# First transposed scores of each attention issued ahead of two projection blocks and the fifth step's maximum scores

### What is the reference?

```python
q = (x @ Wq + bq); k = (x @ Wk + bk); v = (x @ Wv + bv)        # 16 heads of q, 4 groups of k and v
scores = einsum('bgjtd,bgsd->bgjts', q, k) * D ** -0.5
scores = where(causal, scores, -inf)
out = einsum('bgjts,bgsd->bgjtd', softmax(scores), v)
x = x + out                    # the second layer: out @ Wo + bo
```

### Which lines change?

On TensorE the second and third projection block of the second token half and the maximum scores of the fifth step move from ahead of the loop to behind the first transposed scores. On ScalarE the high parts of these two blocks move behind the first two exponentials. VectorE's order is not touched. Both attentions are changed.

```diff
@@ ScalarE
                 replicated(l, range(NREP))
                 qkv_high(l, 1, 0)
                 neg_max(l, 0)
-                for i in range(1, 3):
-                    qkv_high(l, 1, i)
...
                 for n in range(B * G // 2):
                     on_all_queries(2 * n)
+                    if n == 0:
+                        for i in range(1, 3):
+                            qkv_high(l, 1, i)
                     replicated(l, REP_IN_STEPS.get((n, "late"), ()))
@@ TensorE
                 qkv(l, 1, 0)
                 transposed_max(0)
-                qkv(l, 1, 1)
-                scores_late(4)
-                qkv(l, 1, 2)
                 pe.wait_ge(sem("hot"), 5 * (l + 1))
                 for n in range(B * G // 2):
                     scores_all_queries(2 * n)
                     if n == 0:
+                        qkv(l, 1, 1)
+                        scores_late(4)
+                        qkv(l, 1, 2)
                         pe.wait_ge(sem("qkv_lo"), 6 * l + 6)
```

### What did one profiled run look like?

One profiled execution on the slowest core, in us unless ns is written; L12 is line 12 of the kernel. 1 busy time (PEld: TensorE's weight loads), 2 busy tenths in 40 slices (PEclk: granted clock), 3 DMA queues, 4 the chain that ended last, 5 costly groups with the idle time before them and its releaser, 6 DMA issues. The chain is left out here.

```text
span 729.4 us, 10749 instructions
## 1 busy us (share of the span) xinstructions
PE 653.3 (90%) x3873; PEld 474.2 (65%) x3873; DVE 380.9 (52%) x860; ACT 276.3 (38%) x489; POOL 205.5 (28%) x241
## 2 busy tenths in 40 slices
PE   1999977999989999999982999989899999799994
PEld 1756645778856666666651756667578887588873
DVE  8556753753343333333326555857944446944444
ACT  3556555334312121212113566654653333233331
POOL 7013450257201212121227023560212322123220
PEclk9999999999999999999996999999899999999998
DMA  2600019473321121212116000010102121021200
GB/s 80 220 1 2 2 61 415 170 285 113 129 80 30 37 38 30 45 30 44 22 23 216 1 1 3 23 45 0 44 1 88 43 84 48 0 87 43 73 0 30
DMA packets 20594, 48.94 MB, mean 67 GB/s; under 512 B 2368, under 2 KB 13504, under 8 KB 20544
## 3 DMA queue, kind: packets, MB, share of 16 engines
q1 hardware_dynamic: 16464, 43.11, 17.1%
q0 software_dynamic: 4080, 5.15, 4.1%
HBM read 37.82 MB, written 10.43 MB: 66 GB/s over the span
## 5 line engine op out<-in xcount | busy, mean ns | idle before, releaser
L384 POOL TENSOR_TENSOR W1L<-W1R,W1H 128x1024 fp32r<-128x1024 f32 (+1 forms) x28 | 52.2, 1867 | 145.3 <-ACT W1H L520 145.3
L1710 PE MATMUL PB<-WE,XGT 128*128 x184 | 84.5, 603 | 0.4 <-issue 0.4
L493 POOL DMA_INDIRECT total<-RY,out_row x23 | 36.0, 1565 | 155.8 <-DVE RY L1169 155.8
L886 DVE TENSOR_REDUCE MX<-PB 128x2 f32<-128x512 f32 (+1 forms) x96 | 60.6, 683 | 35.8 <-PE PB L1411 35.6
L718 ACT ACTIVATE RHT<-PB 128x512 f32<-128x512 f32 x23 | 13.7, 597 | 141.9 <-PE PB L1753 141.9
L615 ACT ACTIVATE P<-PB 128x512 f32<-128x512 f32 x96 | 52.1, 595 | 23.7 <-PE PB L1488 19.7
L520 ACT ACTIVATE XKh<-XK 128x512 fp32r<-128x512 f32 x42 | 26.6, 633 | 82.7 <-DVE XK L1262 81.4
L1254 DVE TENSOR_TENSOR XM<-SK,PB 128x512 f32<-128x512 f32 x28 | 19.2, 686 | 72.1 <-PE PB L1318 38.3
L1710 PEld LDWEIGHTS PB<-WE,XGT 128*128 128x128 f32 x184 | 34.0, 194 | 34.8 <-issue 34.7
L1760 PE MATMUL PB<-WE,RHT 128*128 x230 | 55.7, 389 | 0.8 <-ACT RHT L718 0.8
L1760 PEld LDWEIGHTS PB<-WE,RHT 128*128 128x128 f32 x230 | 41.8, 190 | 12.5 <-issue 7.7
(11 more groups left out here) (269 smaller groups left out, 1585.2 us busy)
## 6 DMA issues: line engine op xcount, KB each, us to landing
WE<-in_we SPq DMA_DIRECT2D x16, 960.0 KB, 7.7
W1R<-in_w SPq DMA_DIRECT2D x14, 768.0 KB, 4.4
WR<-in_w SPq DMA_DIRECT2D x10, 384.0 KB, 3.5
slots<-empty SPq DMA_DIRECT2D x1, 2990.0 KB, 11.8
XG<-slots SPq DMA_DIRECT2D x23, 130.0 KB, 2.1
X<-in_x SPq DMA_DIRECT2D x4, 256.0 KB, 4.5
total<-X SPq DMA_DIRECT2D x1, 1024.0 KB, 4.7
X<-total SPq DMA_DIRECT2D x4, 256.0 KB, 3.6
```

Source lines behind the costliest of these rows:

```text
L384: g.tensor_tensor(dst, src, f32(hi), ALU.subtract).then_inc(sem(then), 1)
L493: g.indirect_dma_start(out=total0, out_offset=bass.IndirectOffsetOnAxis(ap=out_row[:, i % 4:i % 4 + 1], axis=0), in_=RY[:, i % 2, :], in_o ...
L886: v.tensor_reduce(out_(slot), bank_view(PB[A_BANKS[(2 * unit + slot) % 4]][:]), axis=AX.X, op=ALU.max)\
L1710: last = mm(PB[3 * (j % 2) + n][:], XGT[:, j % 2, kt, :], cols_of(ev, kt * WGU + n * 512, 512), start=kt == 0, stop=kt == KT - 1)
```

### How long did it take before?

| | before |
|---|---|
| median of 3 runs | 730.73 us (728.76 to 731.89) |
| the profiled execution's own time | 731.6 us |
| its span | 729.4 us |
| TensorE matmul (PE) busy | 653.3 us (90%) |
| TensorE weight load (PEld) busy | 474.2 us (65%) |
| VectorE (DVE) busy | 380.9 us (52%) |
| ScalarE (ACT) busy | 276.3 us (38%) |
| GpSimd (POOL) busy | 205.5 us (28%) |
| mean granted TensorE clock | 0.979 |

### What was expected?

The prediction took TensorE to set the pace around the change. To 730.73 us it added 4.4 us, about 2.2 us (1.5 + 0.73) of lost cover per attention, and took nothing off: 735.1 us, range 732.2 to 737.0.

### What happened to the run time?

New time over old: 1.0096, so slower.

| | before | after |
|---|---|---|
| median | 730.67 us (8 runs, 728.5 to 733.79) | 738.22 us (8 runs, 735.14 to 740.09) |
| the profiled execution's own time | 731.6 us | 737.23 us |
| its span | 729.4 us | 735.0 us |
| PE busy | 653.3 us | 655.7 us |
| mean granted clock of the profiled execution | 0.979 | 0.974 |

The ratio of the runs is 1.0096 with a 95% interval of 1.0071 to 1.0122: 7.0 us slower, 5.2 to 8.9 (the medians lie 7.6 us apart). The forecast was 735.1 us with a range up to 737.0 us, so the direction was right and the size too small. Measured again beside other kernels the ratio was 1.0091, 1.0067 to 1.0114.

The account below looks back on a forecast made before the run.

Parts of the forecast that it names:

- two waits lose their cover: Around the transposed scores in each attention, TensorE idles for NM and the third block's low half: about 2.2 us, together 4.4.
- 1.5 + 0.73: Per attention: about 1.5 us idle for NM, plus 0.73 us of the low half's 1.63 us that transposed scores had covered.
- ScalarE's earlier start buys nothing: First exponentials leave ScalarE earlier, but it follows TensorE before the later waits, so the gain is spent: nothing taken off.
- The later waits that the forecast looked at: In the first attention TensorE later waits 0.8 us for P and 0.7 us for QS; claimed not to shrink.
- the sum: Whole kernel: 730.73 us before plus 4.4 us of new TensorE waits in two attentions gives 735.1 us.
- The range: Whole kernel's time: 732.2 to 737.0 us around 735.1 us; slower by over 0.5% had chance 0.70.
- rival of the forecast: Earlier ScalarE removes both later waits in each attention, 3.0 us, ending at 732.1 us; chance of within 0.5%: 0.28.

### Why was the prediction too low?

The forecast was 735.1 us, 4.4 us more than before; measured were 7.0 us more (5.2 to 8.9), and 6.2 us by the means of all runs. In short: about 4 us are two waits of TensorE per attention that lost their cover, and about 2.2 us are a lower granted clock, which the forecast left out.

- **That nothing is removed and two waits lose their cover: right, and the main cause.** TensorE, which otherwise runs almost without a pause around the change, waited 1.51 us for the negated maxima in each attention, where a projection block had stood, and 1.57 us instead of 0.90 us for the low half of the third block. That is 2.18 us in each attention and 4.36 us in both; forecast were 1.5 + 0.73 and 4.4 us. Runs show it too: at one and the same granted clock the changed kernel is 4.0 us (+- 0.4) slower than before, and with only the first attention changed 1.9 us (+- 0.4).
- **That ScalarE's earlier start buys nothing, so nothing was taken off: nearly right.** The later waits that the forecast looked at did stay, at 0.8 us for exponentials and 0.7 us for queries. But in the second attention ScalarE's 1.28 us load of the exponentials' table moved into a wait, and a group of scores that had taken 0.84 us took 0.51 us; 0.34 us came back there. The forecast did not see it. With it the new waits are 4.0 us net.
- **The step that failed: the sum priced the new waits by their length alone, at a clock that was taken to stay as it was.** The changed kernel's granted clock is 0.9735 in the mean of 14 runs against 0.9772 in 37 of before, which is 39.1 against 33.3 us at 1.2 GHz. By the slope of time on clock over all runs, 595 us for a whole unit, that is 2.2 us, and 4.0 + 2.2 is the 6.2 us between the means. In one trace of the changed kernel TensorE waited 1.57 us up to 427.49 us, and 2.1 us later its clock fell from 2.4 to 1.2 GHz for 6.8 us, which cost 3.0 us: more than the 2.18 us by which the attention's two waits had grown. The other three such waits in the two traces of this kernel had no fall behind them, so it is a chance and not a fixed price.
- **What brings the clock down** was tested with spare matmuls in the waits. With the wait for the low half filled the mean clock was 0.9769 and the kernel at 735.8 us, 4.4 us over before, which is the sum forecast. With only the wait for the maxima filled it stayed at 0.9740 and 737.6 us. The kernel before, made late by nine spare matmuls in each attention but given no idle time, kept 0.9767. That points to idle time and not to being late, and most likely to the second wait. It is not settled: these differences are two to three standard errors, and with both waits filled the clock was 0.9755, only halfway back.
- **The range** ended at 737.0 us. It reached 1.9 us above the sum, and no term or rival of the forecast stands for a lower clock, though the profile before already had one: 17.1 us at 0.50 from 387.6 us, begun within a 12.9 us wait of TensorE ahead of the second attention.

The Trainium skill, "TensorE: Matmul & The Clock Gate", section "A second HAM failure mode: psum-queue depth-cycling", tells of a kernel in which frequent short pauses between groups of matmuls make the clock swing between its two levels. The trace here agrees in part: it shows a fall to 0.50 behind a 1.57 us pause and short groups of 64-row matmuls, but a single pause and not a row of them.

The Trainium skill's same page, in "What's actually happening", says that what the gate looks at runs free of the kernel's start, so that the point of a change varies. The two traces of the same changed program fit that: in the second attention one falls at 492.2 us, the other at 429.6 us. No run here shows that this is the reason.

### What carries over to other kernels?

When the engine that sets the pace must wait for a result that goes through two other engines (here 1.5 us by ScalarE and VectorE), keep independent work between the request and the use; starting a consumer early that is not the bottleneck paid back only 0.34 us of 4.4 here. When a reordering opens a pause on TensorE, price it twice: its length, and the chance that the granted clock falls behind it, 3.0 us for each fall of 6.8 us here. To compare such kernels take many runs and look at time against clock, since two traces of one program had their falls in different places.

### What did the runs show of the hardware?

A reordering with less idle time need not be faster than one with more. With the second projection block put back ahead, only the wait for the low half (1.56 and 1.86 us) was left of the two, yet the kernel took 739.6 us (4 runs), against 738.2 us with both (8 runs): its clock fell for 6.8 us within 2 us of that wait, in both attentions, and its mean was 0.968 against 0.9735. The clocks differ by more than their noise, the times do not. Why this order is more prone to it than the changed one isn't settled by four runs.

The clock also falls, or doesn't, at one and the same quiet place: at the end of the first attention TensorE was busy 0.73 of 3.40 us both before and after the change, and the clock behind it was 1.00 in the one trace and 0.50 in the other.
